# h written over x, eight chunks gathered during the q projection, and the residual projection moved into the edge loop

**Profiler page.** One profiled execution on the slowest core, in us unless ns is written; L12 is line 12 of the kernel. 1 busy time (PEld: TensorE's weight loads), 2 busy tenths in 40 slices (PEclk: granted clock), 3 DMA queues, 4 the chain that ended last, 5 costly groups with the idle time before them and its releaser, 6 DMA issues. The chain is left out here.

```text
span 2458.0 us, 68766 instructions
## 1 busy us (share of the span) xinstructions
PE 2246.5 (91%) x14569; PEld 1819.7 (74%) x14570; DVE 1759.9 (72%) x7421; ACT 1141.8 (46%) x2765; POOL 1625.4 (66%) x1815
## 2 busy tenths in 40 slices
PE   5979998989999999999999999999999999999994
PEld 3757666767777777777777777788878888877883
DVE  5857666767767777777777777777777777784367
ACT  2544444444444444444444454444544544554454
POOL 2037777777777777777777777777777777502354
PEclk8989999999999999999999999999999999999997
DMA  6344444444444444444444444444444444340024
GB/s 210 106 137 131 130 130 130 130 130 129 131 135 133 130 130 130 130 130 130 131 130 130 130 130 130 130 130 132 133 133 130 130 130 130 94 124 7 0 62 138
DMA packets 140340, 302.96 MB, mean 123 GB/s; under 512 B 33710, under 2 KB 76833, under 8 KB 140312
## 3 DMA queue, kind: packets, MB, share of 16 engines
q0 software_dynamic: 75264, 205.62, 28.8%
q1 hardware_dynamic: 62910, 96.62, 12.0%
q10 hardware_dynamic: 2138, 0.40, 0.1%
HBM read 282.87 MB, written 19.65 MB: 123 GB/s over the span
## 5 line engine op out<-in xcount | busy, mean ns | idle before, releaser
L785 POOL DMA_INDIRECT work<-h_rows,idx x1568 | 1485.7, 948 | 481.5 <-issue 464.5
L865 PE MATMUL bank<-work 128*128 x3520 | 836.6, 380 | 0.0
L819 PE MATMUL bank<-q,onehot 128*128 x5304 | 740.9, 275 | 44.8 <-DVE work L924 37.0
L924 DVE SCALAR_TENSOR_TENSOR work<-bank,work 128x257 bf16<-128x257 f32 x1764 | 646.5, 425 | 142.0 <-SPq L757 135.7
L865 PEld LDWEIGHTS bank<-work 128*128 128x128 f32 x3520 | 634.6, 190 | 79.0
L819 PEld LDWEIGHTS bank<-q,onehot 128*128 128x128 bf16 x5304 | 508.8, 98 | 132.4 <-issue 68.7
L886 ACT ACTIVATE work<-work 128x1 f32<-128x1 f32 x440 | 129.5, 294 | 838.2 <-DVE work L981 838.2
L890 ACT COPY work<-bank 128x256 f32<-128x256 f32 x880 | 284.6, 375 | 233.0 <-PE bank L852 233.0
L913 DVE TENSOR_SCALAR onehot<-dst_words,node 128x512 bf16 x443 | 172.9, 390 | 262.8 <-issue 181.1
L852 PE MATMUL bank<-ident,work 128*128 128x128 f32 x1760 | 286.5, 285 | 71.2 <-ACT work L887 64.6
L852 PEld LDWEIGHTS bank<-ident,work 128*128 128x128 f32 x1760 | 184.1, 140 | 222.9 <-ACT work L887 222.7
(11 more groups left out here) (182 smaller groups left out, 1410.2 us busy)
## 6 DMA issues: line engine op xcount, KB each, us to landing
dst_words<-dst_short SPq DMA_DIRECT2D x99, 512.0 KB
work<-h_rows,idx POOLq DMA_INDIRECT x1568
h_rows<-work SPq DMA_DIRECT2D x49, 128.0 KB, 1.7
r_rows<-work SPq DMA_DIRECT2D x49, 128.0 KB, 1.7
work<-r_rows SPq DMA_DIRECT2D x49, 128.0 KB, 2.0
acc<-in_x SPq DMA_DIRECT2D x4, 1536.0 KB, 15.5
work<-in_x SPq DMA_DIRECT2D x48, 128.0 KB, 2.1
out<-work SPq DMA_DIRECT2D x48, 128.0 KB, 1.9
```

The lines of the kernel that those rows point to most:

```text
L785: pool.indirect_dma_start(rows[:, u, j, 0:D], None, h_rows, bass.IndirectOffsetOnAxis(idx[:, half, u * J + j:u * J + j + 1], 0)).then_inc( ...
L819: last = nc.tensor.matmul(banks[j][:, 0:D1], onehot[:, k, j, :], q3[:, bass.ds(b, 1), c, 0:D1], start=(c == 0), stop=(c == 2))
L865: last = nc.tensor.matmul(banks[6 + k][:, 0:D1], probs[:, j, :], rows[:, bass.ds(slot, 1), j, :], start=(j == 2), stop=(j == 1))
L924: last = nc.vector.scalar_tensor_tensor(out=product[:, j, 0:D1], in0=banks[j][:, 0:D1], scalar=SCALE, in1=rows[:, bass.ds(slot, 1), j, :], ...
```

**Starting point.**

| what | value |
| --- | --- |
| median of three runs | 2464.18 us (2461.82 to 2465.07) |
| the profiled execution's own time; its span | 2460.01 us; 2458.0 us |
| busy: PE, DVE, ACT, POOL | 2246.5, 1759.9, 1141.8, 1625.4 us |
| PE and DVE busy in 40 to 50 us | 0.31 and 0.44 us |
| last q operation of the first stage begins | 160.42 us |
| first gather of the edge stage begins; first dot product | 165.59 us; 176.56 us |
| last gather, within | 2130 to 2140 us |
| PE busy in 300 to 1000 us; in 1000 to 2100 us | 642.12 us; 1053.12 us |

**Reference program.**

```python
h = jnp.maximum(_layernorm(x), 0.0)
q, k, v = h @ wq + bq, h @ wk + bk, h @ wv + bv
scores = jnp.sum(q[dst] * k[src], axis=-1) * D ** -0.5 + (edge_weight[:, None] @ we + be)[:, 0]
exp_s = jnp.exp(scores - jax.ops.segment_max(scores, dst, num_segments=n)[dst])
denom = jax.ops.segment_sum(exp_s, dst, num_segments=n)
attn = exp_s / jnp.maximum(denom[dst], 1e-12)
out_e = jax.ops.segment_sum(v[src] * attn[:, None], dst, num_segments=n)
y = layer_norm(h + out_e + (h @ ws + bs), g1, b1)
z = layer_norm(y + linear(gelu(linear(y, w_ff1, b_ff1)), w_ff2, b_ff2), g2, b2)
out = x + z
```

**Modification.** h is written over x in `acc` and stored four blocks at a time; no buffer of h is waited for. Normalisation runs ahead of q by two or three blocks a turn. The measurement of the second half of x is three blocks a turn, and the planning of the steps stays where it was (`PLAN = 13`). GpSimd gathers the first eight chunks when all of h is stored, before the edge stage; the edge stage gathers from chunk 8 on. The product with `ws` leaves the first stage: `ws` gets the identity added (so that the residual h is in the product), stays in `wv_sb`'s place, and each trip of eight steps loads one block of h, turns it, projects it and stores the result. `wv`, `b2` and `b_ff2` are loaded at the start of the last stage.

```diff
@@ first stage, SyncE
-                for b in range(1, B - 3):
-                    store_r(b - 1)
-                    store_h(b + 3)
+                def store_h(k):
+                    first, end = 4 * k, min(4 * k + 4, B)
+                    sp.wait_ge(h_done, end)
+                    sp.dma_start(h_rows[first * P:end * P, :].rearrange("(b p) d -> p b d", p=P), acc[:, first:end, 0:D]).then_inc(h_out[k // 3], 16)
...
@@ first stage, GpSimd
+                pool.wait_ge(ws_in, 3 * 16)
+                for c in range(DC):
+                    last = g.tensor_tensor(ws_sb[:, c, c * P:(c + 1) * P], ws_sb[:, c, c * P:(c + 1) * P], ident[:], ALU.add)
+                last.then_inc(identity_added, 1)
...
+                clear(0)
                 for k in range(4):
-                    clear(k * XG, (k + 1) * XG)
-                clear(FULL, NB)
+                    pool.wait_ge(h_out[k], 3 * 16)
+                pool.wait_ge(h_out[4], 16)
+                for u in range(G):
+                    for j in range(J):
+                        pool.indirect_dma_start(rows[:, u, j, 0:D], None, h_rows, bass.IndirectOffsetOnAxis(idx[:, 0, u * J + j:u * J + j + 1], 0)).then_inc(rows_in[u][j], 16)
+                for k in range(1, 5):
+                    clear(k)
@@ first stage, ScalarE
-                    if b >= 4:
-                        act.wait_ge(r_done, b - 3)
-                        act.wait_ge(h_stored[b % 4], b // 4 * 16)
-                    nc.scalar.activation(h_now[:, b % 4, :], acc[:, b, 0:D], ACT.Relu, bias=nmr[:, b:b + 1], scale=rstd[:, b:b + 1]).then_inc(h_done, 1)
+                        nc.scalar.activation(acc[:, b, 0:D], acc[:, b, 0:D], ACT.Relu, bias=nmr[:, b:b + 1], scale=rstd[:, b:b + 1]).then_inc(h_done, 1)
+                def normalised(b):
+                    return min(B, 4 + 2 * b if 4 + 2 * b <= XH else XH + 3 * (b - (XH - 4) // 2))
...
                     first_part(b)
-                    if b + 3 < B:
-                        normalise(b + 3)
+                    normalise(normalised(b - 1), normalised(b))
@@ first stage, VectorE
-                dve.wait_ge(x_in[2], 16)
-                dve.wait_ge(x_in[3], 16)
-                dve.wait_ge(x_rest_in, 16)
...
-                        add_h(b - 1)
...
-                        for other in range(XH + 2 * b, min(XH + 2 * b + 2, B)):
+                        for other in range(XH + 3 * b, min(XH + 3 * b + 3, B)):
+                            if other % XG == 0:
+                                dve.wait_ge(x_in[other // XG] if other < FULL else x_rest_in, 16)
@@ first stage, TensorE
-                    if b >= 2:
-                        pe.wait_ge(r_done, b - 1)
-                    nc.tensor.matmul(banks[4 + k][:, 0:D], onesb_rows, s_bias3[:, 0:D], start=True, stop=False)
-                    for c in range(DC):
-                        last = nc.tensor.matmul(banks[4 + k][:, 0:D], hT[:, k, c * P:(c + 1) * P], ws_sb[:, c, :], start=False, stop=(c == DC - 1))
-                    last.then_inc(hws_ready, 1)
@@ edge stage, TensorE
+                def turn_h(turn):
+                    pe.wait_ge(h_back, turn * 16 + 16)
+                    pe.wait_ge(r_copied, turn + 1)
+                    for c in range(DC):
+                        last = nc.tensor.transpose(banks[5][:, D + c * P:D + (c + 1) * P], h_in[:, c * P:(c + 1) * P], ident[:])
+                    last.then_inc(hTe_ready, 1)
+                def project_h(turn):
+                    pe.wait_ge(hTe_copied, turn + 1)
+                    nc.tensor.matmul(banks[5][:, D:2 * D], onesb_rows, s_bias3[:, 0:D], start=True, stop=False)
+                    for c in range(DC):
+                        last = nc.tensor.matmul(banks[5][:, D:2 * D], hT_e[:, c * P:(c + 1) * P], ws_sb[:, c, :], start=False, stop=(c == DC - 1))
+                    last.then_inc(r_ready, 1)
...
+                        if steps == U and u == 2:
+                            turn_h(pe.snap(pe.to_reg(r * NW + i), min_val=0, max_val=B * NW))
+                        if steps == U and u == 5:
+                            project_h(pe.snap(pe.to_reg(r * NW + i), min_val=0, max_val=B * NW))
@@ edge stage, ScalarE
+                def copy_hTe(turn):
+                    act.wait_ge(hTe_ready, turn + 1)
+                    nc.scalar.copy(hT_e, banks[5][:, D:2 * D]).then_inc(hTe_copied, 1)
+                    act.dma_start(h_in, h_rows[bass.ds((turn + 1) % B * P, P), :]).then_inc(h_back, 16)
+                def copy_r(turn):
+                    act.wait_ge(r_stored, turn * 16 + 16)
+                    act.wait_ge(r_ready, turn + 1)
+                    nc.scalar.copy(r_out, banks[5][:, D:2 * D]).then_inc(r_copied, 1)
+                def store_r(turn):
+                    act.wait_ge(r_copied, turn + 2)
+                    act.dma_start(r_rows[bass.ds(turn % B * P, P), :], r_out).then_inc(r_stored, 16)
...
+                        for at, body in ((3, copy_hTe), (6, copy_r), (7, store_r)):
+                            if steps == U and u == at:
+                                body(act.snap(act.to_reg(r * NW + i), min_val=0, max_val=B * NW))
@@ last stage
+                load_r(0, 0)
+                sp.dma_start(wv_sb[:], wv.rearrange("(c p) n -> p c n", p=P)).then_inc(out_in, 16)
...
+                pe.wait_ge(out_in, 16)
```

More of the change, by code:

```diff
@@ L57, in gnn_layer @@
     XH = 2 * XG
-    MEASURED = ceil_div(B - XH, 2)
+    MEASURED = ceil_div(B - XH, 3)
+    PLAN = 13
     HEAD = ceil_div(T + B, U) * U + 2 * U
@@ L86, in gnn_layer @@
         wv_sb = sb("wv_sb", [P, DC, D])
-        bias_names = ["bs", "bv", "g1", "b1", "g2", "b2", "b_ff2"]
+        bias_names = ["bs", "b2", "b_ff2", "bv", "g1", "b1", "g2"]
         bias = sb("bias", [P, len(bias_names), D])
         row_of = {n: bias[:, k, :] for k, n in enumerate(bias_names)}
+        h_in, hT_e, r_out = (bias[:, k, :] for k in range(3))
         bff1_col = sb("bff1_col", [P, FC])
@@ L129, in gnn_layer @@
         slots = lambda k, n: part(k * n).rearrange("p (k n) -> p k n", k=k)
[L130 to L137, removed]
+        ROWS = S * J * D1
+        rows = part(ROWS).rearrange("p (u j n) -> p u j n", u=S, j=J)
         s_bias3 = part((D1 + 1) // 2, BF16)
         onesb_rows = part(P // 2, BF16)
-        h_now = slots(4, D)
+        EDGE_FIRST = used[0]
+        ws_sb = wv_sb[:]
+        wqk = halves(DC * D1)
+        q_bias3 = part((D1 + 1) // 2, BF16)
         hT = slots(2, D)
@@ L143, in gnn_layer @@
         q_bias = q_rest[:, 1, :]
-        sorted_k, sorted_b, all_b, row_k, row_b, free_row = (part(HEAD) for _ in range(6))
+        sorted_k, sorted_b = part(HEAD), part(HEAD)
+        free_row = sorted_b
+        plan_rows = bias[:, 1:, :].rearrange("p k n -> p (k n)")
+        all_b, row_k, row_b = (plan_rows[:, k * HEAD:(k + 1) * HEAD] for k in range(3))
         below_i = part(1, I32)
@@ L151, in gnn_layer @@
         is_sorted = part(1)
-        trips_f, quads_f, last_f = (part(1) for _ in range(3))
+        trips_f, quads_f, last_f, rounds_f = (part(1) for _ in range(4))
         trips_i, quads_i = (part(1, I32) for _ in range(2))
         node_i = part(NB, I32)
-        dst_a = part(EDGE_N, I32)
+        used[0] = 0
+        w_both = part(2 * DC * D)
+        wq_sb, wk_sb = (w_both[:, k * DC * D:(k + 1) * DC * D].rearrange("p (c n) -> p c n", c=DC) for k in range(2))
+        wqT, wkT = halves(DC * D1), halves(DC * D1)
+        bq_col = part(DC)
+        bias_hi, bias_mid = (part((D1 + 1) // 2, BF16) for _ in range(2))
+        bias_rest = part(D1)
+        assert used[0] <= ROWS and 3 * HEAD <= 6 * D
         spare_at = [0]
@@ L179, in gnn_layer @@
         dst_b = q_words[:, at:at + EDGE_N]
-        at += EDGE_N
+        dst_a = q_words[:, at + EDGE_N:at + 2 * EDGE_N]
+        at += 2 * EDGE_N
         src_i = q_words[:, at:at + RG * P].rearrange("p (g n) -> p g n", g=RG)
@@ L185, in gnn_layer @@
         dst_s, pad_s = short[:, 0:EDGE_N], short[0:1, EDGE_N:EDGE_N + EP - E]
-        assert (at + 2 * RG * P) // WORDS_B >= SHORT_FIRST - 1 and STAGED_FIRST > MEASURED + 18
+        assert (at + 2 * RG * P) // WORDS_B >= SHORT_FIRST - 1 and STAGED_FIRST > PLAN + 8
         SHORT_FIRST = (at + 2 * RG * P) // WORDS_B
@@ L198, in gnn_layer @@
         h_done, hT_ready, hT_copied = sem("h_done"), sem("hT_ready"), sem("hT_copied")
-        h_stored = [sem(f"h_stored{k}") for k in range(4)]
+        h_out = [sem(f"h_out{k}") for k in range(5)]
         q_ready, hi_done, rest_done, mid_done, lo_done = (sem(n) for n in ("q_ready", "hi_done", "rest_done", "mid_done", "lo_done"))
-        hws_ready, r_done = sem("hws_ready"), sem("r_done")
-        r_stored = [sem(f"r_stored{k}") for k in range(4)]
+        identity_added = sem("identity_added")
+        rows_in = [[sem(f"rows_in{u}_{j}") for j in range(J)] for u in range(S)]
```

(111 more changed lines are left out.)

59 lines of the change are left out of this document (21 added, 38 removed).

**Outcome.** Change in run time: -1.7%.

| | before | after |
| --- | --- | --- |
| median, us | 2463.06 (2461.82 to 2465.07, 4 runs) | 2420.37 (2417.61 to 2423.06, 4 runs) |
| ratio, 95% interval | | 0.9825 (0.9812 to 0.9837) |
| span of the profiled execution, us | 2458.0 | 2415.7 |
| first stage: to the edge stage's first instruction on ACT, a table load | 162.70 | 130.98 |
| edge stage: from there to the last stage's reciprocal on DVE | 1995.8 | 1984.7 |

The account below looks back on a forecast made before the run. PE was taken to bound the first stage, GpSimd's gather the early edge stage and PE the late one. Gains of 12 + 8 + 17 less 2 made 35 us, about 2430 us; forecast 2432 us, between 2405 and 2460 us.

Parts of the forecast that it names:

- ACT's waits for stores of h: First stage: h in place removes ACT's 15.7 us wait for early stores of h, counted as 12 us gained.
- The first stage's pace: First stage without the ws product: blocks take 92 us instead of 106 us, less about 6 us planning; 8 us gained.
- The edge stage, 17 us: Edge stage: early chunks against the moved product's 0.16 us a step, 1976 us against about 1993 us; 17 us gained.
- its first term: Edge stage: eight chunks gathered early take 40 us off GpSimd's chain, of which about 30 us remain.
- wv at the start of the last stage: Last stage: loading wv at its start costs about 2 us.
- The strongest way to the other side: Edge stage: inserted groups stall the pipeline 1 us a step pair late, 2485 us in all; slower had chance 0.11.

**Why the prediction was right, and what it mis-sized.**

The forecast was 2432 us, 2405 to 2460 us, and faster; it took 2420.4 us. The direction was right, and the gains and the price lay where they were forecast. The sizes were off, and in opposite directions: by span the first stage gave 31.7 us where 20 us were forecast, the edge stage 11.1 us where 17 us were. That the sum of 35 us lies near the 42.7 us measured is in part luck.

**The main cause.** Three things were taken off the path, and one put back on it. No store of h or r holds up the first stage any more: the kernel before, with h in place and r not stored, entered its edge stage 15.6 us earlier (147.13 against 162.70 us). TensorE no longer does the product with ws there: with the product put back, its result not stored, the edge stage began at 153.6 us and without it at 132.4 us, 21.2 us. The first eight chunks are already gathered: two kernels without the moved product had edge stages of 2015.7 us and, with early gathers, 1991.4 us, 24.3 us. And the moved product costs the edge stage 9.8 us (1993.2 against 1983.4 us). The new order of the first stage (normalising ahead, the early gathers, clearing behind them) costs it 6.5 to 8 us: with waits for stores gone and the product in it, it ended at 147.1 us in the old order and at 153.6 or 155.1 us in the new. Of the 6.5 us, 2.8 lie behind the last cast of q (5.7 against 3.0 us to the edge stage); which part of the new order costs the rest was not run. By size: -15.6 - 21.2 + 7 - 24.3 + 9.8 = -44 us, against -42.3 us between the two profiled spans. The sum is of runs of different kernels and is no closer than a few us.

**ACT's waits for stores of h: 12 us forecast for h in place, of 15.7 us in the trace. The size was nearly right, the cause only half.** All of it was won. But h in place would not have won it alone, as the prediction had it. With only that changed, the first stage got 3.6 us shorter, as VectorE then stood 12.1 us before its buffers of r, whose stores were behind the same loads. It needs both that h has no buffers and that r is not stored in the stage. The store of h that held ACT up was issued behind loads of edge lists, and stores of h in the first 70 us landed up to 17.4 us after issue with a median of 1.9 us. The Trainium skill, "DMA: Bandwidth & Descriptors", section "Two DMAs through the same engine are not ordered", says that descriptors within one queue of one DMA engine start in order; a store behind 1.6 MB of loads that lands late agrees with that.

**The first stage's pace, 8 us: too small, the step that failed.** The prediction said that 92 us of blocks, and 6 us for planning, would stand where 106 us stood. The first half came out right: from the first cast of q to the last the change takes 27.37 to 125.23 us, 97.9 us. That is two misses that cancel: late blocks take 1.25 and not 1.45 us, but of the 52.0 us from the twentieth cast (73.23 us) on, 29 blocks at 1.25 us are only 36, and in the other 16 us, not 6, the loop did not keep its pace; in 88.6 to 94.2 us alone VectorE's planning held ACT up for 5.9 us. The second half is wrong: the same casts of the kernel before went from 27.13 to 159.04 us, 131.9 us, and 116.2 us without the 15.7 us of waits. The 106 us were 49 blocks at the late pace of 2.17 us, and left out 10 us in which the loop did not keep it. So this term is 116.2 - 97.9 = 18 us, of which the later barrier (4.41 against 2.31 us of idle time at the table load) takes 2 us back.

**The edge stage, 17 us: too large, by its first term.** The prediction let GpSimd's gather set the pace up to 57% of the chunks and TensorE after it, earlier than before. So it was: VectorE waits for rows the last time at 1306.92 us, some 60% of the chunks by my estimate from 5.03 us a chunk, and in the kernel before at 1804.10 us, some 83%. Of the eight chunks I expected 30 us to remain, and 24.3 us did, since the ninth chunk's gather waits until the first chunk is used up, 19.0 us into the stage. For the moved product the expectation was a price only late, where TensorE is full. The price is 9.8 us where the sum held 30 - 17 = 13 us; late steps take 4.30 and not 4.23 us, 0.07 us more, less than half of the 0.16 us taken. The product itself is not smaller than thought: by its rows of 1650 to 2050 us (12.3, 4.2 and 3.3 us for 12 trips) it keeps TensorE busy 1.65 us a trip where 1.3 us were taken, by estimate 91 us in 55 trips. TensorE's idle time of 1000 to 2100 us fell from 46.9 to 37.0 us, so some of it was hidden late too; what hid the rest of it there is not shown.

24.3 - 9.8 = 14.5 us by these runs, 11.1 us between the profiles of before and after. Those two profiles give both terms without a test kernel. GpSimd gathers with hardly a gap to its last chunk: its last gather begins 1969.3 us into the edge stage before and 1946.0 us after, 23.3 us earlier, the head start. What TensorE and VectorE still have to do from there on grew from 26.6 to 38.7 us, 12.1 us, and the moved product is what was added to their loop. The difference is the 11.1 us, to rounding.

**wv at the start of the last stage, 2 us: 0.6 us** in all. TensorE did wait 1.06 us for it.

**The strongest way to the other side**, that each inserted group stalls the pipeline for 1 us a pair of steps, did not happen: 9.8 us over 55 trips are 0.18 us a trip. But there was another danger that no row of before showed, and that two versions of this change fell into: with bit masks on the values from which waits are computed, some 24 more instructions of DVE a trip, the whole change took 2612.7 and 2583.0 us, slower than the kernel before it. With 97 more instructions ahead of the same loop the latter took 2430.0 us.

**What to carry to other kernels.**

Before crediting one change with the end of a wait, look for what else stands behind the same transfers: freeing the buffers of h alone gained 3.6 us, together with the stores of r 15.6 us. Where one engine paces early steps and another late ones, work moved onto the second costs mostly where it is full, here 9.8 us for some 91 us of TensorE's time, and a head start for the first is kept in full if the first works without a gap from then on. Take a stage's length from its first to its last instruction, not from its pace times its blocks.

**What the runs showed of the hardware that I had not expected.**

A loop of DVE can be slow for where it lies. The change's edge loop, with bit masks on the values from which its waits are computed, took 2146.0 us in one place and 1993.2 us when it began 97 instructions later. In the slow place DVE's instruction queue moved 287 packets, 2.35 MB, and not 18, 0.15 MB: 269 packets more over 55 trips are 4.9 of 8.2 KB each in every trip. DVE then stands still as the trip begins: 35.8 us in 11 waits in 400 us, 3.3 us a trip, which by estimate is 180 us in 55 trips, where the kernel lost 153 us. Here are two of them (timeline of its DVE):

```profile
1504.08 0.75 DVE L1020 CUSTOM_DVE_ANT_0 work<-bank,work 128x512 f32<-128x512 f32 x1 [3.37 <-issue]
...
1542.68 0.75 DVE L1020 CUSTOM_DVE_ANT_0 work<-bank,work 128x512 f32<-128x512 f32 x1 [2.96 <-issue]
```

The mean granted clock of TensorE was 0.951 in that run, 0.978 in the fast one. The Trainium skill, "Runtime: NRT & Kernel Launch", section "Instruction fetch mechanics", says that a taken branch whose target lies outside the current window of two pages forces a fetch before the engine goes on. The packets and the stalls agree with it; the size of the window was not tested here. The place alone was shown for one pair of kernels. In the seven other kernels that were run the queue's 0.15 MB, or 2.35 to 2.36 MB, goes with the fast or slow edge stage each time.
